# Node chunks handled in pairs with four buffers, and the target gather cut in three

## The chip, the cores and the metric

The kernel runs on one core of a Trainium2 chip. The metric is the device time of one execution in microseconds (us), the median of several runs. One further execution is profiled; all rows below come from it.

## The reference

Four graph layers over 100,000 nodes with 32 features and 25,000 edges; after each, x becomes the layer norm (over the 32 features, no scale or shift) of x plus the layer's output. Layer 0 propagates ten times over the edges, scaled by degrees; layers 1 and 2 are attention layers; layer 3 adds, at each target, the edge-weighted source rows.

```python
edge_index = jnp.stack([src, dst])
x = _layernorm(x + _L0_gnn_ref(x, src, dst), axis=-1)
x = _layernorm(x + _L1_gnn_ref(x, edge_index, w, fc_w, fc_b, bias), axis=-1)
x = _layernorm(x + _L2_gnn_ref(x, ..., src, dst, edge_type_86), axis=-1)
x = _layernorm(x + _L3_gnn_ref(x, edge_weight, edge_index, 100000), axis=-1)
```

A node that no edge touches needs none of the edge work: its row is normed, the mean-free attention bias `bc` is added, and it is normed again, each norm once more folded into a changed epsilon. The kernel does this for all 100,000 rows ("node stage") and later overwrites the rows that edges touch.

## The kernel before

The code is one block with a hand-written stream for each engine; the streams meet in semaphores. In order of time:

- **Histogram** (DVE lines 981 to 987, ScalarE `high_digits`, TensorE `count_group`, line 2405): node degrees are counted by one-hot matmuls. Meanwhile POOL gathers the source rows of x into XS: `gather_edges` (line 487) issues one indirect DMA for each of T = 196 columns of 128 edges.
- **Node table** written by SP (line 563). POOL waits for it and then gathers the degrees of each edge's source into SW (line 742, 196 columns) and, without a pause, the target rows of x into XD (line 743, 196 columns). XD is first read by DVE at line 1870, late in the kernel.
- **Node stage** (DVE `node_chunk`, line 1046; ScalarE `take_roots`, line 2171; SP `node_load`, `node_store`, `node_next`). The rows are cut into 20 chunks of 125 partitions by 40 rows of 32 features. Two buffers take turns. DVE does all of the arithmetic of a chunk but the two square roots: row sums, centring, squares, sums of squares, scaling, the bias, squares and sums again, scaling. ScalarE takes each root, for which DVE stops. SP stores a chunk, waits until the store has landed, and loads the chunk after next into the same buffer.
- **Rank stage** (DVE `rank_batch`, line 1092; TensorE `rank_transposes` and `rank_counts`, lines 2435 and 2451; ScalarE `copy_transposed`, line 2235): edges with a repeated source get ranks, four columns a batch. DVE comes to it when the degrees (`s_ns`) and all node stores (`s_nout`) have landed (lines 1228 and 1229). A batch is 16 and 4 transposes, 16 count matmuls and 32 matmuls of line 2467, with DVE and ScalarE in between.
- **Lists** (DVE from line 1640): POOL gathers list 0 from `full_d` (line 750), then, after a wait for the payload, the payload (line 754), then list 1 from list 0's sums (line 815), and then eight more rounds. TensorE has a single matmul or transpose now and then here (`carry`, `column_row`).
- After this come the attention and relation stages, which the change does not touch.

POOL carries out its stream in order: what stands ahead of a list gather delays it.

Of the kernel before, what the change touches and what calls it, by code (L numbers as in the profile page):

```python
# [5 lines left out]
ALU = mybir.AluOpType  # L6
ACT = mybir.ActivationFunctionType
# [61 lines left out]
def gnn_resnorm(nc, x, src, dst, etype, eweight, w1, fc_w, fc_b, bias1, w2, w_comp, w_self, A1w, A1b, A2w, A2b,  # L69
# [53 lines left out]
    with ctx:  # L123
# [183 lines left out]

        nsq = Y[:, 0:CR * D]
        nxs = (sb("nx", [P, CR * D])[:, :], YW[:, at + GT * P:at + GT * P + CR * D])
        assert at + GT * P + CR * D <= CW * D  # L310
        nr1 = roots[:, 0:CR]
        nsq3 = v3(nsq)
        dupay, drow = nxs[0][:, 0:CW * 4], nxs[0][:, CW * 4:CW * 4 + LW].bitcast(I32)
# [14 lines left out]
        s_const = sem("pool_constants_ready")  # L328
        s_cst2 = sem("masks_ready")
        s_ids = sem("node_indices_ready")  # L330
        s_slot = sem("ring_slot_ready")
# [4 lines left out]
        s_oh, s_ohi = sem("low_onehots_ready"), sem("high_onehots_ready")  # L336
        s_hidig, s_hfar = sem("digits_ready"), sem("high_distances_ready")
        s_ohu = sem("onehots_used")
# [23 lines left out]
        s_ri = sem("root_wanted")  # L362
        s_nin = [sem(f"node_chunk_loaded{b}") for b in range(2)]
        s_nok = sem("node_chunk_done")
# [57 lines left out]

        NODE_STEPS = 14
        ROWS_AHEAD, ROWS_BEHIND = 4, 10
        assert CH % 2 == 0 and NG == 7 * ROUNDS == 4 * (SINGLES - 1) + 1 and SINGLES <= 2 * ROUNDS
        single_groups = [range(4 * k, min(4 * k + 4, NG)) for k in range(SINGLES)]
# [59 lines left out]

        def gather_edges(pool, table, idx, dest, w, landed):

            for t in range(T):
# [31 lines left out]
        def _(sp):  # L521
# [46 lines left out]
            def node_load(c, b=0):  # L568
                sp.dma_start(nxs[b][0:NODE_P, :], node_rows(x, c)).then_inc(s_nin[b], 16)

            def node_store(c, b=0):
                sp.wait_ge(s_nok, c + 1)
                sp.sem_inc(s_tick[4], 1)
                sp.dma_start(node_rows(out, c), nxs[b][0:NODE_P, :]).then_inc(s_nout, 16)

# [11 lines left out]
            for b in range(2):  # L587
                node_load(b, b)
            with sp.Fori(0, CH // 2 - 1) as m:
                for b in range(2):  # L590
                    node_next(m * 2 + b, b)
            for b in range(2):
                node_next(CH - 2 + b, b, None)

# [119 lines left out]
        def _(pool):  # L714
# [200 lines left out]
        def _(dve):  # L915
# [54 lines left out]
            digits(srcf, a_s, b_s)  # L970
            dve.sem_inc(s_hidig, 1)

# [4 lines left out]
            st.wait()  # L977
            dve.sem_inc(s_cst2, 1)

# [65 lines left out]

            def node_chunk(n, b=0):

                x3, q3, m = v3(nxs[b])[0:NODE_P], nsq3[0:NODE_P], [nr1[0:NODE_P, :]]
                wide = lambda t: t.unsqueeze(2).to_broadcast([NODE_P, CR, D])
                dve.wait_ge(s_nin[b], n * 16 + 16)  # L1050
                dve.sem_inc(tick, 1)
                st.seq(V.tensor_reduce(m[0], x3, AX.X, ALU.add))
                st.seq(V.tensor_scalar(m[0], m[0], 1.0 / D, None, ALU.mult))
                st.seq(V.tensor_tensor(x3, x3, wide(m[0]), ALU.subtract))
                st.seq(V.tensor_tensor(q3, x3, x3, ALU.mult))
                st.seq(V.tensor_reduce(m[0], q3, AX.X, ALU.add))
                root()
                st.seq(V.reciprocal(m[0], m[0]))
                st.seq(V.tensor_tensor(x3, x3, wide(m[0]), ALU.mult))
                st.seq(V.tensor_tensor(x3, x3, mid(bc[0:NODE_P, :], CR), ALU.add))  # L1060
                st.seq(V.tensor_tensor(q3, x3, x3, ALU.mult))
                st.seq(V.tensor_reduce(m[0], q3, AX.X, ALU.add))
                root()
                st.seq(V.reciprocal(m[0], m[0]))
                st.do(V.tensor_tensor(x3, x3, wide(m[0]), ALU.mult))
                st.wait()
                dve.sem_inc(s_nok, 1)


            with st.loop(CH // 2, 2 * NODE_STEPS) as m:  # L1070
                for b in range(2):
                    node_chunk(m, b)

            st.do(V.memset(rhi[0], 0.0))
            st.do(V.memset(rlo[0], 0.0))
# [334 lines left out]
            def norm_chunk(tiles, i, sq_area=None):  # L1410
# [25 lines left out]
                st.wait()  # L1436
            nsquare, nroot = [0], [0]

# [363 lines left out]
            def unlisted_scale(i):  # L1802

                half, inv = roots[:, 0:RC], bank[2][:, 256:256 + RC]
                dve.wait_ge(s_sqr, i + 1)
                st.seq(V.tensor_reduce(half, v3(pairs[0][:, 0:RC * D]), AX.X, ALU.add))
                dve.sem_inc(s_rtw, 1)
                dve.wait_ge(s_rtr, i + 1)
# [356 lines left out]
        def _(act):  # L2165
# [18 lines left out]
            act.wait_ge(s_const, 13)  # L2184
            act.wait_ge(s_hidig, 1)

# [22 lines left out]

            node_kinds = ("first", "all")  # L2210
            take_roots(node_kinds, CH)

            nsquare, nroot = [0], [0]

# [59 lines left out]
            for i in range(ROUNDS):  # L2274
                half = roots[:, 0:RC]
                act.wait_ge(s_sqw, i + 1)
                A.activation(pairs[0][:, 0:RC * D], xn, ACT.Square).then_inc(s_sqr, 1)
                act.wait_ge(s_rtw, i + 1)
                A.activation(half, half, ACT.Sqrt, scale=ROOTS["first"][0] / D,
                             bias=eps_t["first"][:, 0:1]).then_inc(s_rtr, 1)  # L2280
# [115 lines left out]
        def _(pe):  # L2396
            M = nc.tensor
            tick = s_tick[3]
            pe.wait_ge(s_cst2, 1)

# [258 lines left out]
```

## Time and profile before

| what | value |
|---|---|
| median of 3 runs | 3752.72 us (3719.49 to 3765.47) |
| the profiled execution | 3761.33 us, of which the span from the first to the last instruction is 3759.6 us |
| busy, as a share of the span | DVE 55%, POOL 46%, PE 16%, ACT 15% |
| granted TensorE clock, mean | 0.551 of full speed |

A busy share is a mean over stages with different limits. No engine is near 100%: most of the span is some engine waiting for another, so each stage is to be read by itself. In the trace, PE is TensorE, DVE is VectorE, ACT is ScalarE, POOL is GpSimd and SP the sync engine; a bracket behind an instruction tells how long its engine had sat idle before it and what ended that, where "issue" is nothing that the profile shows and "remote" or "unknown" a sender that it does not know.

### The profile page before, as it was taken

What the parts mean: (1) busy time and instruction counts of PE and PEld (TensorE: products, weight loads), DVE (VectorE), ACT (ScalarE), POOL (GpSimd) and SP (SyncE); (2) the same over time, 40 slices, a digit from 0 to 9 for tenths busy, and PEclk for the clock granted to TensorE, in tenths of its full rate; (3) what the DMA queues carried; (4) which work ended last, traced back from release to release, by engine and by line L of the source; (5) the groups of instructions that cost most, each with busy time, mean ns of one, the idle gap of its engine ahead of it and who ended that gap; (6) DMA issues with size and microseconds to landing.
All of it is one profiled execution on the core that took longest, in us unless ns stands there. A gap on an engine that the chain in (4) does not pass through costs nothing. (4 is left out here: it accounts for less than half of the span.)

```text
span 3759.6 us, 24704 instructions
## 1 busy us (share of the span) xinstructions
PE 583.2 (16%) x3578; PEld 348.9 (9%) x3578; DVE 2058.4 (55%) x3755; ACT 574.6 (15%) x1342; POOL 1721.2 (46%) x1741
## 2 busy tenths in 40 slices
PE   1116600001181000000002022121033323000000
PEld 0003300000061000000002001010011112000000
DVE  2006778873078545553896625217555546767552
ACT  1007711110030000000002002132122212000000
POOL 6760077777600325555456661520223442244665
PEclk7558955555595555555556555555555555555555
DMA  5000022220000111222121110110000000110000
GB/s 170 13 12 0 0 84 72 73 75 13 12 0 0 46 20 14 25 28 43 52 53 22 47 8 5 49 41 0 4 4 4 5 5 4 41 14 5 8 8 7
DMA packets 100773, 101.68 MB, mean 27 GB/s; under 512 B 58048, under 2 KB 92528, under 8 KB 98808
## 3 DMA queue, kind: packets, MB, share of 16 engines
q0 software_dynamic: 53664, 20.91, 6.4%
q1 hardware_dynamic: 47064, 80.35, 5.9%
q14 instruction: 39, 0.32, 0.0%
q8 instruction: 6, 0.10, 0.0%
HBM read 38.06 MB, written 60.81 MB: 26 GB/s over the span
## 5 line engine op out<-in xcount | busy, mean ns | idle before, releaser
L490 POOL DMA_INDIRECT SW<-node_table,srci x196 | 220.2, 1124 | 266.2 <-DMA node_table<-RB 203.4
L883 POOL DMA_INDIRECT out_dram<-z4w,oidx x98 | 96.2, 982 | 472.3 <-ACT oidx L2380 442.6
L481 POOL DMA_INDIRECT out_dram<-ring,ridx x196 | 204.8, 1045 | 202.9 <-DVE ridx L2120 144.2
L986 DVE TENSOR_SCALAR YW<-YW,b_d 128x784 f16<-128x784 f16 x196 | 83.9, 428 | 283.7 <-remote 203.3
L490 POOL DMA_INDIRECT XD<-in_x_dram,xdi x196 | 197.5, 1008 | 62.6 <-issue 62.6
L490 POOL DMA_INDIRECT XS<-in_x_dram,xsi x196 | 186.6, 952 | 81.8 <-issue 62.3
L2413 PE MATMUL banks<-YW 128*128 128x392 f16 x784 | 159.7, 358 | 266.2 <-issue 173.5
L465 POOL DMA_INDIRECT cring<-sums_by_list,cidx x128 | 123.8, 968 | 121.4 <-issue 79.5
L465 POOL DMA_INDIRECT cring<-sums_by_edge,cidx x56 | 52.8, 943 | 272.7 <-DVE cidx L1535 250.6
L2178 ACT ACT_TABLE_LOAD x42 | 53.9, 1283 | 685.9 <-DVEq L1041 593.4
L2495 PE MATMUL banks<-tl,dcar 128*128 128x32 f32 (+1 forms) x14 | 4.4, 404 | 851.3 <-DVEq L1334 664.4
L764 POOL DMA_INDIRECT ring<-x_by_edge,aidx x96 | 96.1, 1001 | 66.7 <-issue 29.0
L764 POOL DMA_INDIRECT ring<-rgcn_table,aidx x56 | 61.2, 1093 | 111.9 <-DMA aidx<-rows 93.4
L883 POOL DMA_INDIRECT out_dram<-e4w,oidx x98 | 96.3, 983 | 29.8 <-issue 29.8
L2413 PEld LDWEIGHTS banks<-YW 128*128 128x128 f16 x784 | 76.0, 102 | 350.3 <-issue 310.4
L2060 DVE TENSOR_TENSOR pq<-banks,RB 128x128 f32<-128x128 f32 x49 | 14.1, 288 | 170.6 <-remote 90.9
L2605 PE MATMUL banks<-ident_h,xw 128*128 128x128 f16 x196 | 27.2, 288 | 458.8 <-ACT xg L2317 388.3
L1224 DVE COPY_PREDICATED YW<-banks,YW 128x2176 f32<-128x2176 int32 (+7 forms) x16 | 95.3, 5959 | 0.6
L2626 PE MATMUL banks<-w,xw 128*128 128x512 f16 x196 | 92.3, 626 | 0.0
L781 POOL DMA_INDIRECT attention_by_edge<-ring,aidx x48 | 47.1, 982 | 93.0 <-DMA ring<-YW 75.5
L2200 ACT ACTIVATE YW<-YW 128x1024 f16<-128x1024 f16 x49 | 51.8, 1057 | 246.3 <-remote 239.5
L800 POOL DMA_INDIRECT repeated_edges_by_src<-ring,aidx x64 | 72.0, 1125 | 30.9 <-issue 23.8
(606 smaller groups left out, 3404.0 us busy)
## 6 DMA issues: line engine op xcount, KB each, us to landing
nx<-in_x_dram SPq DMA_DIRECT2D x10, 625.0 KB
YW<-in_x_dram SPq DMA_DIRECT2D x10, 625.0 KB
out_dram<-nx SPq DMA_DIRECT2D x10, 625.0 KB
out_dram<-YW SPq DMA_DIRECT2D x10, 625.0 KB
sums_by_list<-RB SPq DMA_DIRECT2D x2, 1800.0 KB
sums_by_edge<-RB SPq DMA_DIRECT2D x1, 3528.0 KB, 9.8
sums_by_list<-RB SPq DMA_DIRECT2D x2, 1600.0 KB
XS<-in_x_dram,xsi POOLq DMA_INDIRECT x196
```

What stands on the lines that cost most here:

```text
L465: pool.indirect_dma_start(out=row, out_offset=None, in_=table, in_offset=off).then_inc(s_lland[v][h], 16)
L481: pool.indirect_dma_start(out=table, out_offset=off, in_=ring_row(h, j, w), in_offset=None, bounds_check=limit, oob_is_err=False).then_inc ...
L490: pool.indirect_dma_start(out=dest[:, t * w:(t + 1) * w], out_offset=None, in_=table, in_offset=bass.IndirectOffsetOnAxis(ap=idx[:, t:t + ...
L764: pool.indirect_dma_start(out=ring_row(h, j, D), out_offset=None, in_=table, in_offset=bass.IndirectOffsetOnAxis(ap=aidx[:, h, j:j + 1], a ...
L800: pool.indirect_dma_start(out=table, out_offset=bass.IndirectOffsetOnAxis(ap=aidx[:, h, j:j + 1], axis=0), in_=ring_row(h, j, w), in_offse ...
L883: pool.indirect_dma_start(out=out[:, :], out_offset=bass.IndirectOffsetOnAxis(ap=oidx[:, b, t:t + 1], axis=0), in_=oring[b][:, t * D:(t + ...
L986: V.tensor_scalar(oh_lo[0][:, j, :], iota_w, col(b_d), None, ALU.is_equal)
L1224: st.seq(V.copy_predicated(back(t3_[:, n:T, :]), back(bitp[:, n:T].unsqueeze(2).to_broadcast([P, T - n, w])), back(t3_[:, 0:T - n, :])))
L2178: A.activation(roots[:, :], roots[:, :], ACT.Sqrt, scale=ROOTS[kind][0] / D, bias=eps_t[kind][:, 0:1]).then_inc(s_dve, 1)
L2200: A.activation(oh_hi[b].rearrange("p j n -> p (j n)"), hi_far.rearrange("p j n -> p (j n)"), ACT.Relu, scale=-1.0, bias=1.0).then_inc(s_oh ...
L2413: last = M.matmul(bank[2 * k + h][:, 0:HH], oh_hi[b][:, j, k * P:(k + 1) * P], oh_lo[k][:, j, h * HH:(h + 1) * HH], start=False, stop=False)
L2626: M.matmul(bank[c][:, :], x16[:, b, c * P:(c + 1) * P], w16[:, 0:NB * D], start=True, stop=True).then_inc(s_msg, 1)
```

## The change

- **Node stage.** Chunks are handled in pairs: DVE does each step for both chunks of a pair before the next step. ScalarE squares the centred rows (into `node_sq`) as well as taking the roots. The division by 32 and the centring become one instruction, with the row sums and roots held in PSUM (`node_row`). Four chunk buffers lie in SW; the pair in use is picked by a register (`node_buf`), so that the body of the loop holds one pair and runs 10 times. SP keeps four loads going in turn. Since SW is used later by the rank stage, DVE waits for all stores ahead of clearing `rhi` and `rlo`.
- **Target gather.** Of the 196 columns of XD, 136 stay where they were, 44 are issued after list 0's gather, 16 after the payload's.
- **Semaphores.** Three semaphores of the start are merged into `s_ids` with counts 1, 2, 3, and the later users of `s_sqw`, `s_sqr`, `s_rtw`, `s_rtr` count from 2 x 20 on.

```diff
-        nxs = ...; nr1 = roots[:, 0:CR]
+        node_x = [spare[:, b * CR * D:(b + 1) * CR * D] for b in range(4)]
+        node_buf = lambda h, k: spare[0:NODE_P, bass.ds(h * (2 * CR * D) + k * (CR * D), CR * D)]
+        node_sq = (Y[0:NODE_P, 0:CR * D], nxs[1][0:NODE_P, :])
+        node_row = [bank[6 + b][0:NODE_P, 0:CR] for b in range(2)]
...
-        NODE_STEPS = 14
+        NODE_STEPS = 2 * (2 + 1 + 3 + 1 + 2)
+        XD_EARLY, XD_MID = 136, 180
...
                 node_store(c, b)
                 node_stored(c)
                 if n is not None:
-                    node_load(c + 2, b)
+                    sp.wait_ge(s_nin[b % 2], c * 8 + (32 - 8 * (b % 2)))
+                    node_load(c + 4, b)
...
-            gather_edges(pool, x[:, :], xdi, XD, D, s_xd)
+            gather_edges(pool, x[:, :], xdi, XD, D, s_xd, range(0, XD_EARLY))
...
             list_dma(pool, 0, n0, 0, 0, TW, full_d[:, :])
+            gather_edges(pool, x[:, :], xdi, XD, D, s_xd, range(XD_EARLY, XD_MID))
             pool.wait_ge(s_payw, 16)
...
             list_dma(pool, 1, n1, 0, 0, 4, pay_d[:, :])
+            gather_edges(pool, x[:, :], xdi, XD, D, s_xd, range(XD_MID, T))
             pool.wait_ge(s_ltabw[0], n0 * 16)
...
+            def node_pair(m, h):
...
+                for k in range(2):
+                    dve.wait_ge(s_nin[k], m * 32 + h * 16 + 16)
+                    dve.sem_inc(tick, 1)
+                    st.seq(V.tensor_reduce(row[k], x3[k], AX.X, ALU.add))
+                    st.seq(V.scalar_tensor_tensor(out=x3[k], in0=wide(row[k]), scalar=-1.0 / D, in1=x3[k],
+                                                  op0=ALU.mult, op1=ALU.add))
+                    dve.sem_inc(s_sqw, 1)
+                for k in range(2):
+                    squares_seen(k, 0)
+                    st.seq(V.tensor_reduce(row[k], q3[k], AX.X, ALU.add))
+                    dve.sem_inc(s_rtw, 1)
+                for k in range(2):
+                    roots_seen(k, 0)
+                    st.seq(V.reciprocal(row[k], row[k]))
+                    st.seq(V.tensor_tensor(x3[k], x3[k], wide(row[k]), ALU.mult))
+                    st.seq(V.tensor_tensor(x3[k], x3[k], mid(bc[0:NODE_P, :], CR), ALU.add))
+                    dve.sem_inc(s_sqw, 1)
+                for k in range(2):
+                    squares_seen(k, 1)
+                    st.seq(V.tensor_reduce(row[k], q3[k], AX.X, ALU.add))
+                    dve.sem_inc(s_rtw, 1)
+                for k in range(2):
+                    roots_seen(k, 1)
+                    st.seq(V.reciprocal(row[k], row[k]))
+                    st.seq(V.tensor_tensor(x3[k], x3[k], wide(row[k]), ALU.mult))
+                    dve.sem_inc(s_nok, 1)
+
+            with st.loop(CH // 4, 2 * NODE_STEPS) as m:
+                with st.loop(2, NODE_STEPS) as h:
+                    node_pair(m, h)
+
+            dve.wait_ge(s_nout, 16 * CH)
             st.do(V.memset(rhi[0], 0.0))
...
+            with act.Fori(0, CH // 4) as m:
+                with act.Fori(0, 2) as h:
+                    for phase, kind in enumerate(("first", "all")):
+                        for k in range(2):
+                            act.wait_ge(s_sqw, m * 8 + h * 4 + (2 * phase + k + 1))
+                            act.sem_inc(tick, 1)
+                            A.activation(node_sq[k], node_buf(h, k), ACT.Square).then_inc(s_sqr, 1)
+                        for k in range(2):
+                            act.wait_ge(s_rtw, m * 8 + h * 4 + (2 * phase + k + 1))
+                            act.sem_inc(tick, 1)
+                            A.activation(node_row[k], node_row[k], ACT.Sqrt, scale=ROOTS[kind][0] / D,
+                                         bias=eps_t[kind][0:NODE_P, 0:1]).then_inc(s_rtr, 1)
```

## Rows read from the trace of the kernel before

**Rows 1.** Busy time by stretch (columns in the first line)
```profile
core 0: us, PE busy (x) PEld busy (x) DVE busy (x) ACT busy (x) POOL busy (x), PEclk, DMA share, GB/s
23.00:273.00 250.00, 39.43 (x116) 12.68 (x116) 26.93 (x70) 30.46 (x77) 186.58 (x196) 0.54 0.26 71
299.00:456.00 157.00, 119.34 (x668) 63.22 (x668) 114.95 (x334) 140.78 (x361) 0.00 (x0) 0.98 0.00 0
880.00:1032.00 152.00, 21.60 (x76) 8.62 (x74) 3.26 (x10) 3.02 (x4) 103.08 (x110) 0.51 0.09 12
1345.00:1401.00 56.00, 2.76 (x8) 1.87 (x8) 35.63 (x125) 5.79 (x2) 0.13 (x1) 0.50 0.11 27
```
**Rows 2.** Line 490 by destination: ns min/median/max, then first and last start in us
```profile
L490 POOL DMA_INDIRECT XS<-in_x_dram,xsi x196: 940/944/1117, 23.7 to 271.7; - x196
L490 POOL DMA_INDIRECT SW<-node_table,srci x196: 940/947/2052, 476.0 to 757.7; - x196
L490 POOL DMA_INDIRECT XD<-in_x_dram,xdi x196: 940/944/2047, 759.4 to 1018.2; - x196
```
**Rows 3.** Timeline of PE in the rank stage: start, us, what, [idle before]
```profile
876.81 1.87 PE L2443 MATMUL banks<-ident_h,YW 128*128 128x128 f16 x16 [29.34 <-issue]
...
949.12 0.37 PE L2467 MATMUL banks<-SW 128*128 128x256 f16 x1 [3.13 <-issue]
...
1031.78 0.39 PE L2457 MATMUL banks<-YW 128*128 128x256 f16 x1 [0.33 <-issue]
...
1038.38 5.19 PE L2467 MATMUL banks<-SW 128*128 128x256 f16 x32 [1.35 <-ACT SW L2239]
```
**Rows 4.** Timeline of DVE in the rank stage
```profile
951.86 1.29 DVE L1109 TENSOR_TENSOR SW<-banks,SW 128x512 f16<-128x512 f32 x2 [43.95 <-issue]
1033.32 0.42 DVE L1116 SCALAR_TENSOR_TENSOR YW<-banks,YW 128x256 f32<-128x256 f32 x1 [80.17 <-remote]
...
1043.73 0.42 DVE L1116 SCALAR_TENSOR_TENSOR YW<-banks,YW 128x256 f32<-128x256 f32 x1 [2.57 <-PE banks L2467]
```
**Rows 5.** Timeline of POOL beside the node stage and the rank stage
```profile
483.47 1.43 POOL L490 DMA_INDIRECT SW<-node_table,srci  x1 [0.30 <-issue]
...
952.01 0.94 POOL L490 DMA_INDIRECT XD<-in_x_dram,xdi  x1 [0.30 <-issue]
```
**Rows 6.** Timeline of DVE: parts of the first node chunk, and the stage's end
```profile
480.85 1.49 DVE L1052 TENSOR_REDUCE roots<-nx 125x40 f32<-125x1280 f32 x1 [10.47 <-DMA nx<-in_x_dram]
...
484.11 1.49 DVE L1055 TENSOR_TENSOR YW<-nx 125x1280 f32<-125x1280 f32 x1
...
489.06 0.40 DVE L1058 RECIPROCAL roots<-roots 125x40 f32<-125x40 f32 x1 [1.94 <-ACT roots L2178]
...
496.23 0.40 DVE L1064 RECIPROCAL roots<-roots 125x40 f32<-125x40 f32 x1 [0.66 <-DVE roots L1062]
...
498.41 1.49 DVE L1052 TENSOR_REDUCE roots<-YW 125x40 f32<-125x1280 f32 x1 [0.26 <-DVE nx L1065]
...
844.05 0.23 DVE L1230 MEMSET RB<- 128x208 f32 x1 [5.85 <-DMA out_dram<-YW]
```
**Rows 7.** ScalarE's squares elsewhere, groups by line: busy us, mean ns
```profile
L2221 ACT ACTIVATE RB<-XS 128x896 f32<-128x896 f32 x7 | 6.6, 950 | 74.0 <-DVEq L1450 72.5 <-issue 1.4
```
**Rows 8.** Timeline of SP: second load, first store, next load
```profile
470.34 0.49 SPq L569 DMA_DIRECT2D YW<-in_x_dram  x1
498.45 0.29 SPq L574 DMA_DIRECT2D out_dram<-nx  x1
505.62 0.30 SPq L569 DMA_DIRECT2D nx<-in_x_dram  x1
```
**Rows 9.** Timeline of POOL: first payload issue, first issue of list 1
```profile
1400.87 0.94 POOL L465 DMA_INDIRECT cring<-payload,cidx  x1 [56.25 <-DVE cidx L1535]
...
1434.91 0.94 POOL L465 DMA_INDIRECT cring<-sums_by_list,cidx  x1 [14.37 <-DVE cidx L1535]
```
**Rows 10.** Timeline of DVE: a lone transpose's answer beside the gather
```profile
847.51 0.29 DVE L1175 TENSOR_REDUCE car<-banks 128x1 f32<-128x128 f32 x1 [0.66 <-PE banks L2473]
```

More of the change, by code:

```diff
@@ L362, in gnn_resnorm @@
         s_ri = sem("root_wanted")
-        s_nin = [sem(f"node_chunk_loaded{b}") for b in range(2)]
+        s_nin = [sem(f"node_chunk_of_pair_loaded{k}") for k in range(2)]
         s_nok = sem("node_chunk_done")
@@ L421, in gnn_resnorm @@
         s_msg, s_msgu = sem("basis_products_ready"), sem("basis_products_used")
-        NODE_STEPS = 14
+        NODE_STEPS = 2 * (2 + 1 + 3 + 1 + 2)
         ROWS_AHEAD, ROWS_BEHIND = 4, 10
-        assert CH % 2 == 0 and NG == 7 * ROUNDS == 4 * (SINGLES - 1) + 1 and SINGLES <= 2 * ROUNDS
+        XD_EARLY, XD_MID = 136, 180
+        assert CH % 4 == 0 and NG == 7 * ROUNDS == 4 * (SINGLES - 1) + 1 and SINGLES <= 2 * ROUNDS
         single_groups = [range(4 * k, min(4 * k + 4, NG)) for k in range(SINGLES)]
@@ L485, in dma_pass, with gather_edges @@
                                                     in_offset=off).then_inc(s_land[h], 16)
-        def gather_edges(pool, table, idx, dest, w, landed):
-            for t in range(T):
+        def gather_edges(pool, table, idx, dest, w, landed, columns=range(T)):
+            for t in columns:
                 pool.indirect_dma_start(out=dest[:, t * w:(t + 1) * w], out_offset=None, in_=table,
@@ L584, in node_next @@
                 if n is not None:
-                    node_load(c + 2, b)
-            for b in range(2):
-                node_load(b, b)
[L589 to L593, printed above, removed]
+                    sp.wait_ge(s_nin[b % 2], c * 8 + (32 - 8 * (b % 2)))
+                    node_load(c + 4, b)
+            for b in range(4):
+                if b >= 2:
+                    sp.wait_ge(s_nin[b % 2], 16)
+                node_load(b, b)
+            with sp.Fori(0, CH // 4 - 1) as m:
+                for b in range(4):
+                    node_next(m * 4 + b, b)
+            for b in range(4):
+                node_next(CH - 4 + b, b, None)
             def fetch_moves(n, idx, dest, moved_s, landed_s, k=0, ahead_of_last=None):
@@ L970, in _ @@
             digits(srcf, a_s, b_s)
-            dve.sem_inc(s_hidig, 1)
+            dve.sem_inc(s_ids, 1)
             dve.wait_ge(s_const, 13)
@@ L977, in _ @@
             st.wait()
-            dve.sem_inc(s_cst2, 1)
+            dve.sem_inc(s_ids, 1)
             with dve.Fori(0, NG) as i:
@@ L1044, in root @@
                 dve.sem_inc(tick, 1)
[L1046 to L1067, printed above, removed]
@@ L1070, in _, with squares_seen, roots_seen @@
-            with st.loop(CH // 2, 2 * NODE_STEPS) as m:
-                for b in range(2):
-                    node_chunk(m, b)
+            wide = lambda t: t.unsqueeze(2).to_broadcast([NODE_P, CR, D])
+            def node_pair(m, h):
+                x3 = [v3(node_buf(h, k)) for k in range(2)]
+                q3 = [v3(node_sq[k]) for k in range(2)]
+                row = node_row
+                def squares_seen(k, phase):
+                    dve.wait_ge(s_sqr, m * 8 + h * 4 + (2 * phase + k + 1))
+                    dve.sem_inc(tick, 1)
+                def roots_seen(k, phase):
+                    dve.wait_ge(s_rtr, m * 8 + h * 4 + (2 * phase + k + 1))
+                    dve.sem_inc(tick, 1)
+                for k in range(2):
+                    dve.wait_ge(s_nin[k], m * 32 + h * 16 + 16)
+                    dve.sem_inc(tick, 1)
+                    st.seq(V.tensor_reduce(row[k], x3[k], AX.X, ALU.add))
[21 more added lines that the diff above has]
+                    dve.sem_inc(s_nok, 1)
@@ L2184, in _ @@
             act.wait_ge(s_const, 13)
-            act.wait_ge(s_hidig, 1)
+            act.wait_ge(s_ids, 2)
             def high_digits(i, b, later=True):
@@ L2208, in _ @@
             high_digits(NG - 1, 0)
-            node_kinds = ("first", "all")
-            take_roots(node_kinds, CH)
-            nsquare, nroot = [0], [0]
+            with act.Fori(0, CH // 4) as m:
[10 more added lines that the diff above has]
+                                         bias=eps_t[kind][0:NODE_P, 0:1]).then_inc(s_rtr, 1)
+            nsquare, nroot = [2 * CH], [2 * CH]
             def norm_acts(t, areas, between=None, both=False):
@@ L2275, in _ @@
                 half = roots[:, 0:RC]
[L2276 removed]
+                act.wait_ge(s_sqw, 2 * CH + i + 1)
                 A.activation(pairs[0][:, 0:RC * D], xn, ACT.Square).then_inc(s_sqr, 1)
[L2278 removed]
+                act.wait_ge(s_rtw, 2 * CH + i + 1)
                 A.activation(half, half, ACT.Sqrt, scale=ROOTS["first"][0] / D,
@@ L2398, in _ @@
             tick = s_tick[3]
-            pe.wait_ge(s_cst2, 1)
+            pe.wait_ge(s_ids, 3)
             for c in range(4):
```

20 lines of the change are left out of this document (9 added, 11 removed).

## The prediction

> **What bounds the kernel now.** The page's first part shows that no engine is full, so I cut the span into stretches and asked for each engine's busy time in them [rows 1]. The reader is to compare the second column of numbers, PE's. Between 299 and 456 us POOL is idle and PE does 668 matmuls in 157 us, 4.3 per us. In the stretch before it the same loop of line 2413 runs beside a gather of POOL: 116 matmuls in 250 us, 0.46 per us. Between 880 and 1032 us, the first rank batch beside the target gather, it is 76 in 152 us, 0.50 per us. PE's clock was granted at 0.54 and 0.51 there, the lower level of 1.2 GHz, and near 2.4 GHz in between, but a halved clock is no ninefold loss: beside a steady stream of POOL's indirect DMAs, PE crawls.
>
> Next I read POOL's line 490 [rows 2]. Degrees and targets are one stream of 392 issues from 476.0 to 1018.2 us; it ends at 1018.2 + 0.9 = 1019.1. Then PE's timeline [rows 3]: it reaches the rank stage at 876.81, does one matmul per 2 to 3 us, and only about 1031 comes back to its pace. DVE, who waits for these results, ends the first batch from 1033.32 on and the second ten us later [rows 4]. So from 877 to 1033 the kernel waits neither for DVE nor for the nodes but for the gather to end; PE's answer came 1033.3 - 1019.1 = 14.2 us behind it. This is the place to watch: the node stage, which sets when DVE gets there, ends at 844.05 [rows 6] and has slack behind it.
>
> **The gather, part by part.** Early columns fall from 392 to 196 + 136 = 332. One issue is 0.94 and 0.30 of pause, rounded up to 1.25 us [rows 5]. 195 steps of that are 243.8; the degrees took 757.7 - 476.0 = 281.7, so 37.9 more. The longer issues stand beside DVE instructions that read two tensors in SBUF: 1.43 beside lines 1054 and 1055 [rows 5, 6]; beside line 1109, which reads one from PSUM, POOL keeps 0.94 [rows 4, 5]. A chunk takes 498.41 - 480.85 = 17.56 us and has six such instructions, so 16 chunks have 96: 0.39 each. The changed chunk reads its row values from PSUM, which leaves one (the bias): 20 x 0.39 = 7.8. Bounds: nothing, and 80 x 0.39 = 31 if a PSUM source counted too; I take 7.8, by line 1109. The target gather's own surplus is 258.8 - 243.8 = 15.0, of which 78 us beside chunks explain 10.3; 4.7 belong to DVE's work ahead of the rank stage and stay. The early part then ends at 476.0 + 331 x 1.25 + 7.8 + 4.7 + 0.9 = 903.2 and the first batch at 917.4: 115.9 us earlier.
>
> **Is DVE there in time?** A pair has 14 wide instructions of 1.49 and 4 reciprocals of 0.40: 22.5. What is left of the old chunk beside 9 x 1.49, 1.0 of small ones (two reciprocals and a short product) and 2.6 of root waits is 0.56 in 12 gaps, 0.05 each; 18 gaps give 0.9. Eight meetings with ScalarE and two with loads cost between nothing and 0.66, the plain root wait [rows 6]: a pair is 23.4 to 30.0, I take 27. The squares removed from DVE are hidden on ScalarE: 0.95 for 896 elements [rows 7] is 1.36 for 1280, beside 2.98 of DVE's work on the other chunk; without that cover each would cost its 1.36. The first root of a chunk waits 1.94 - 0.66 = 1.28 longer than the second [rows 6]; even one such surplus in each phase, 2.6 per pair, lies within the slack below. Two loads issued together had landed 10.5 us after the second [rows 6, 8], so a pair's four transfers need some 21, under 27. The stage ends at 480.9 + 270 = 751; the last two stores, one after the other at 505.62 - 498.45 = 7.17 [rows 8], the first one reciprocal and one wide instruction earlier, land at 763, a microsecond of clearing follows. DVE is 80 us earlier than 844.05. PE starts 876.81 - 844.05 = 32.8 later, at 797, 106 before the gather ends. So the pairs themselves are worth little: each could be 10 us longer, at no cost. What they save on DVE the gather swallows, but for its fewer lengthened issues.
>
> **The moved columns.** Every one of the 60 costs its issue. The 44 stand between list 0's gather and the payload's, where POOL is idle 56.25 us [rows 9]: 0.3 + 55.0, and 3.9 if ten meet such a DVE instruction, delay the payload by 2.9 (0 to 15). Behind them wait the payload's trip count and, behind its gather, list 1. In this stretch PE has 8 matmuls [rows 1]; at the crawl of 152 / 76 = 2.0 each they would cost 16, but a lone transpose beside the gather answered in 0.66 [rows 10], so I take nothing. The last 16 take 20.3 where POOL had 14.37 idle [rows 9]: 5.9 more ahead of list 1's gather. Together 8.8 are given back. The late XD is first read much later and costs nothing. The three merged semaphores keep their order; nothing.
>
> **Sum.** -115.9 + 8.8 = -107.1 on the span of 3759.6: 3652.5, with 1.7 around it 3654.2. The profiled execution lies 8.6 above the median of the runs, so against that median: 3646. If PE takes as long to recover as after the first gather (272.6 to at most 299, [rows 1, 2]), 12 us more; with the other upper bounds 3690, with all lower ones 3629.
>
> **Rivals.**
> *First-pass code, not the gather.* PE could be slow because it runs the rank loop's code for the first time; then the stall keeps its length after DVE's arrival and the gain is 80 - 8.8 = 71: 3681. For it: the crawl ends within the first two batches. Against it: the loop of line 2413 crawled for 250 us and then ran ninefold faster with the same code [rows 1]. The Trainium skill ("Runtime: NRT & Kernel Launch", Instruction fetch mechanics) has each engine's code refilled by DMA in blocks, with a stall where a branch leaves the window; by that rule a transfer of code beside the gather would be the cause and this rival's time would hold, and these rows speak against it.
> *The node stage gets no shorter*, because DVE waits for ScalarE or SP at each step. Then all old lengthenings stay: 20.6 chunks x 6 x 0.39 = 48 in place of 7.8, the gather ends at 943.5 and the gain is 75.6 - 8.8 = 67: 3686.
> *Slower: node transfers throttle the gather.* The same bytes move in 270 us instead of 356. If a gather issue takes P us while the stage lasts, 275 / P columns are through at 751 and the rest follow at 1.25. From P = 2.13 the gain is gone; at 2.88, twice the old mean of 1.44, the first batch ends 33 later and with the 8.8 the kernel is 42 slower: 3795. For it: four buffers keep more transfers in flight. Against it: the old stage's issues are 0.94 beside running loads and stores and grow only beside DVE's two-source instructions [rows 2, 5]. The Trainium skill ("DMA: Bandwidth & Descriptors", Queues, rings and completion order) lets every DMA engine take turns between queues a packet at a time, by which a gather's packet waits for the node packet ahead of it; no row here shows what that adds to an issue.
>
> **How the numbers follow.** Forecast 0.66, code 0.10, no shorter stage 0.06, throttled gather 0.11, something unforeseen 0.07. The predicted 3646 is the first's. A range of 3625 to 3706 takes in it nearly whole and the next two: 0.80. Two per cent is 75 us, about what a measurement tells from no change: below 3678 lie 0.60 of the forecast, a third of the next two, some of the rest: faster 0.67; slower by over 2% needs P near 4: 0.06; within 2%: 0.27.
>
> **What would show it.** Right: the last early XD issue near 902 and not 1018; the rank stage's first line 1116 some 14 us behind it; the payload at most a few us behind where DVE asks; the node stage over near 751 with DVE's pairs near 27 and PE idle after it as before. Wrong: PE crawling on after 903 (code), issues over 1.3 us beside the whole node stage (throttling), or the list stages longer by tens of us with PE's answers late beside the 44 columns.

## The result and the profile after: slower by 2.2%

The changed kernel takes 3828.93 us, median of 10 runs (3813.28 to 3848.23), the kernel before 3747.75 (10 runs, 3719.49 to 3765.47): ratio 1.0223, 95% interval 1.0189 to 1.0257. It is slower, clear of the noise; whether by more than 2% the interval leaves open. The profiled execution after has a span of 3839.8 us, 80.2 above the 3759.6 before. Forecast were 3646 us.

First POOL's gathers, grouped by destination (ns min/median/max of one issue, then first and last start in us), beside [rows 2], and then the list gathers:

```profile
L493 POOL DMA_INDIRECT SW<-node_table,srci x196: 942/947/2167, 476.1 to 729.1; - x196
L493 POOL DMA_INDIRECT XD<-in_x_dram,xdi x196: 943/947/2171, 730.4 to 1510.0; - x196
L468 POOL DMA_INDIRECT cring<-sums_by_edge,cidx x56: 942/947/1021, 1284.2 to 1364.5; - x56
L468 POOL DMA_INDIRECT cring<-payload,cidx x16: 942/947/948, 1471.1 to 1489.9; - x16
L468 POOL DMA_INDIRECT cring<-sums_by_list,cidx x128: 942/947/1827, 1511.2 to 1820.6; - x128
```

The degrees took 729.1 - 476.1 = 253.0 us, as forecast (281.7 before): 1.30 us per issue in place of 1.44. The timeline has the last early target column at 914.5, where some 902 were forecast. So the gather did get shorter. But list 0 begins at 1284.2, 21.3 later than before (1262.9 in its timeline); from there to the payload it is 186.9 us where it was 138.0 (1400.87 in [rows 9]), 48.9 more; from the payload to list 1 it is 40.1 where it was 34.0, 6.1 more. These three make 76.3 of the 80.2.

VectorE's timeline in the node stage (start, length, line, [idle before it]) shows the first: the first pair, one from the middle, and one behind the gather's end.

```profile
481.17 1.50 DVE L1073 TENSOR_REDUCE banks<-SW 125x40 f32 x1 [10.64 <-DMA SW<-in_x_dram]
...
493.16 0.42 DVE L1083 RECIPROCAL banks<-banks 125x40 f32<-125x40 f32 x1 [0.26 <-issue]
...
509.25 1.50 DVE L1073 TENSOR_REDUCE banks<-SW 125x40 f32 x1 [0.86 <-DVE SW L1094]
...
570.01 1.50 DVE L1073 TENSOR_REDUCE banks<-SW 125x40 f32 x1 [13.20 <-issue]
571.54 1.49 DVE L1074 SCALAR_TENSOR_TENSOR SW<-banks,SW 125x1280 f32 x1
578.41 1.49 DVE L1073 TENSOR_REDUCE banks<-SW 125x40 f32 x1 [5.38 <-issue]
...
594.54 0.42 DVE L1083 RECIPROCAL banks<-banks 125x40 f32<-125x40 f32 x1 [2.71 <-issue]
...
635.81 1.50 DVE L1073 TENSOR_REDUCE banks<-SW 125x40 f32 x1 [7.61 <-issue]
...
934.76 0.42 DVE L1083 RECIPROCAL banks<-banks 125x40 f32<-125x40 f32 x1 [2.69 <-issue]
...
939.41 0.42 DVE L1083 RECIPROCAL banks<-banks 125x40 f32<-125x40 f32 x1 [0.26 <-DVE SW L1085]
...
952.06 1.50 DVE L1073 TENSOR_REDUCE banks<-SW 125x40 f32 x1 [1.13 <-issue]
...
978.52 1.49 DVE L1073 TENSOR_REDUCE banks<-SW 125x40 f32 x1 [0.83 <-DVE SW L1094]
...
1015.95 0.48 DVE L1102 MEMSET SW<- 128x512 uint32 x1 [11.80 <-DMA out_dram<-SW]
```

The first pair takes 509.25 - 481.17 = 28.1 us, and so do the last ones (26.5), all as forecast. The pair from 570.01 takes 65.8. Every meeting has an idle time in front of it whose end the profile calls "issue". The slow pace begins in the second pair and ends between 934.76 and 939.41, some 24 us behind the gather's last issue. The stage ends at 1016 in place of 751. What an "issue" is here, the sequencer's own rows tell (line 1080, VectorE's signal to ScalarE; all of the stage, and the slow part):

```profile
L1080 DVEq EVENT_SEMAPHORE  x20: 21/701/1398, 491.1 to 988.7; - x20
L1080 DVEq EVENT_SEMAPHORE  x10: 700/701/1398, 588.9 to 869.6; - x10
L1063 DVEq ALU_OP  x15: 4/691/701, 591.0 to 890.6; - x15
```

A semaphore increment of 21 ns takes 700, register arithmetic 691: nobody is awaited, VectorE's own instructions are handled one per 0.70 us or a multiple of it. An instruction of 1.49 us hides two such steps, so a run of wide ones shows no gap; a meeting of three or four short ones costs 2 to 4 us. It is like the crawl of TensorE [rows 3], of which the timeline of the kernel before has these two matmuls beside the gather, 2.80 us or four such steps apart, each weight load 1.40 ahead of its matmul:

```profile
962.48 0.27 PE L2443 MATMUL banks<-ident_h,YW 128*128 128x128 f16 x1 [2.53 <-issue]
965.28 0.27 PE L2443 MATMUL banks<-ident_h,YW 128*128 128x128 f16 x1 [2.53 <-issue]
```

Not every engine falls to it. ScalarE's register arithmetic in the same node stage stays at 35 ns:

```profile
L2242 ACTq ALU_OP  x30: 35/35/35, 484.5 to 992.6; - x30
```

VectorE's slow pace stands again in the list code beside the 44 moved columns (issued from 1365.7 to 1419.5):

```profile
1366.55 0.25 DVE L1627 SCALAR_TENSOR_TENSOR zr<-zr,RB,y 128x32 f32<-128x32 f32 x1 [0.24 <-DVE zr L1627]
...
1375.63 0.25 DVE L1627 SCALAR_TENSOR_TENSOR zr<-zr,RB,y 128x32 f32<-128x32 f32 x1 [1.96 <-issue]
...
1394.87 0.24 DVE L1651 TENSOR_SCALAR tl<-zr,tm 128x32 f32<-128x32 f32 x1 [6.52 <-issue]
1401.48 0.42 DVE L1659 TENSOR_TENSOR prods<-RB,banks 128x256 f32<-128x256 f32 x1 [6.37 <-issue]
```

The question for the experiments: VectorE ran the old node code for 356 us beside the same gather without this. What brings it on?

### The profile page after: what moved, and what is told of

Its sections match the earlier page's. It is cut to its first block, busy times and chain, and to the rows that moved or that the text cites. A ratio compares the mean times of both kernels' runs of the same rounds, so it can differ in the third digit from the quotient of the medians.

```text
span 3839.8 us, 24803 instructions
## 1 busy us (share of the span) xinstructions
PE 566.4 (15%) x3578; PEld 346.6 (9%) x3578; DVE 1993.9 (52%) x3695; ACT 622.2 (16%) x1382; POOL 1698.9 (44%) x1741
## 4 chain that ended last, share of the span: by engine, by line
DVE 21%; issue 18%; another core or an unknown queue 7%; PE 4%; DVEq 4%; ACT 4%; POOL 3%; DMA 2%; ACTq 0%; POOLq 0%; SPq 0%
DVE YW L1252 2%; POOL ring L772 1%; POOL cring L468 1%; DMA cring<-sums_by_list,cidx 1%; PE banks L2664 1%; DVEq L2165 1%; DVE YW L1372 1%; DVE SW L2165 1%; ACT xw L2379 1%; DVE RB L1252 1%; DVE roots L1482 1%; ACT xw L2382 1%; DVE banks L1475 1%; PE banks L2612 1%
## 5 line engine op out<-in xcount | busy, mean ns | idle before, releaser
L493 POOL DMA_INDIRECT SW<-node_table,srci x196 | 191.7, 978 | 265.6 <-DMA node_table<-RB 203.4
L2643 PE MATMUL banks<-ident_h,xw 128*128 128x128 f16 x196 | 26.7, 284 | 457.0 <-ACT xg L2355 388.1
L1073 DVE TENSOR_REDUCE banks<-SW 125x40 f32 x20 | 29.9, 1495 | 111.2 <-issue 96.2
```

## The experiments

Runs of one set share their chip and their runs of the kernel before; chips differ by a per cent, so each result stands beside the median of before from its own set, and a ratio is given with its 95% interval where a run was timed.

### First set: too many instructions in all, or this code?

`split_only`, the old node stage with the gather cut in three:

```diff
-            gather_edges(pool, x[:, :], xdi, XD, D, s_xd)
+            gather_edges(pool, x[:, :], xdi, XD, D, s_xd, range(0, 136))
...
+            gather_edges(pool, x[:, :], xdi, XD, D, s_xd, range(136, 180))
...
+            gather_edges(pool, x[:, :], xdi, XD, D, s_xd, range(180, T))
```

> The kernel before with nothing but the target gather cut in 136, 44 and 16 columns. The node stage is the old one (17.6 us a chunk). Theory A (beside a stream of indirect DMAs all engines together get only so many instructions through; above about 3 per us every one of them drops to about 0.70 us per instruction): the node stage stays as it was and ends near 844, the early gather ends near 945, the first rank batch comes near 958, 75 us earlier; but the 44 columns behind list 0 slow VectorE's instructions there as in the changed kernel, and the payload's gather loses some 49 of that again, the last 16 columns 6: about -20, 3728 us. Theory B (only the pair's own code, register-addressed and in two nested loops, is slow beside the gather): the same node stage and gather, but the 44 columns cost what was forecast, 3 us: about -67, 3681 us.

Measured: 3684.32 us against 3711.77, ratio 0.9891 (0.9822 to 0.996). Node chunks stay at 17.6 to 18.1 us, the last early column is issued at 944.5, list 0 begins at 1180.4 (82.5 earlier), but from there to the payload it is 183.3 us, 45.3 more than before. So the price of the 44 columns has nothing to do with the node stage's new code: beside untouched list code they cost a microsecond each.

`unrolled`, the pairs written out:

```diff
-            with st.loop(CH // 4, 2 * NODE_STEPS) as m:
-                with st.loop(2, NODE_STEPS) as h:
+            for m in range(CH // 4):
+                for h in range(2):
                     node_pair(m, h)
```

(and the same for ScalarE's two loops.)

> The changed kernel with the ten pairs written out for VectorE and ScalarE, so that no address and no wait of the node stage is worked out in a register: some 61 VectorE instructions per pair become about 36. Theory A: the demand falls back under 3 per us, pairs take 27 to 30 us beside the gather, the node stage ends near 765, the early gather near 903, the first rank batch near 918 (140 us earlier than in the changed kernel); the 44 columns behind list 0 still cost some 49: about 3690 us. Theory B: the same node stage, and 3 in place of 49 for the 44 columns: about 3646 us. If the pairs still take over 45 us, neither register nor count is the cause.

Measured: 3662.93 us against 3711.77, ratio 0.9881 (0.9826 to 0.9936), 3.3% under the changed kernel by the two ratios. VectorE is at its own pace (line 1080 at 21 ns throughout, chunks' first step from 480.9 to 745.4), though SP now has the 0.70 us: its line 580 has a median of 700 ns between 530 and 745. List 0 to payload: 170.8, 32.8 more than before. Both theories had foreseen the node stage.

`pe_incs` and `pe_loop`, before with TensorE, idle there, made busy behind each node chunk:

```diff
+            with pe.Fori(0, CH - 1) as c:
+                pe.wait_ge(s_nok, c + 1)
+                for _ in range(24):
+                    pe.sem_inc(tick, 1)
```

(`pe_loop`: one increment and an empty loop of 12 rounds.)

> The kernel before, in which idle TensorE adds 24 semaphore increments after each node chunk but the last (some 28 instructions in 17.6 us, 1.6 per us more); VectorE's code is untouched. Theory A: VectorE falls to about 0.70 us per instruction beside the gather though nothing of its own has changed, chunks take 30 to 57 us instead of 17.6, and the kernel is over 100 us slower than before. Theory B: chunks stay at 17.6 us and the time within 10 us of before.

> As the run with TensorE's semaphore increments, but the 28 instructions per chunk are an empty loop of 12 rounds, which is register arithmetic and branches, with one increment. Theory A with any instruction as the unit: as slow as with the increments. Theory A with semaphore increments as the unit: chunks stay at 17.6 us. Theory B: also 17.6 us.

Measured: 3691.66 and 3715.56 us (one run each) against 3711.77; the chunks' first steps run from 481.1 to 819.8 and from 480.7 to 819.1, as before (480.85 in [rows 6] to 819.3): 17.6 to 18 us each, where theory A, an allowance that all engines share, had 30 to 57. It falls as stated; beside a gather as fast as the changed kernel's it was not tried.

### Second set: VectorE's own count, or its loops and registers?

`dve_incs` (before) and `unrolled_incs` (written-out pairs), both with

```diff
                 st.seq(V.reciprocal(m[0], m[0]))
+                for _ in range(2):
+                    dve.sem_inc(tick, 1)
```

behind each step; `no_ticks`, the changed kernel with

```diff
                     dve.wait_ge(s_sqr, m * 8 + h * 4 + (2 * phase + k + 1))
-                    dve.sem_inc(tick, 1)
```

at the three waits of the pair; `two_pairs`, the changed kernel with

```diff
             with st.loop(CH // 4, 2 * NODE_STEPS) as m:
-                with st.loop(2, NODE_STEPS) as h:
+                for h in range(2):
                     node_pair(m, h)
```

> The kernel before, with two semaphore increments for which nobody waits behind 11 of VectorE's steps in each node chunk: VectorE's 35 instructions per chunk become 57, in the old loop and with the old static addresses. That TensorE's extra instructions changed nothing has felled the shared allowance; theory A2 is an allowance for each engine by itself: beside the gather an engine that asks for more than some 2.0 instructions per us (VectorE's old chunk asks 1.9, the changed pair's first pass 2.2 to 2.4) falls to about 0.70 us each. A2: about 2.9 per us are asked, VectorE falls to the slow pace, chunks take 35 us or more in place of 17.6 and the kernel is over 100 us slower than before. Theory B (the pair's nested loop or its register-addressed buffers): chunks grow by 0.1 us per increment, to about 20 us, node stage over near 885, and the time within 30 us of before.

> The written-out pairs, with two semaphore increments for which nobody waits behind each of VectorE's 18 steps of a pair: 39 instructions per pair become 75, still without a register or a loop. A2: the slow pace is back, pairs take 45 us or more in place of 28, the node stage ends past 950 and the time is 100 us or more above the written-out version. Theory B: pairs take 28 plus 36 times 0.1, some 31 us, node stage over near 810 and the time within 20 us of the written-out version.

> The changed kernel without the ten increments per pair that follow VectorE's waits: 61 instructions per pair become 51, nested loops, register addresses and ScalarE's part stay. A2: 1.9 per us are asked, as much as the old chunk, and pairs stay near 28 us: node stage over near 765, some 100 us faster than the changed kernel. Theory B: the pairs still take 45 to 70 us beside the gather.

> The changed kernel with one loop of five rounds whose body holds two pairs, on VectorE and ScalarE: buffers have fixed addresses and each wait counts with one register. Theory B with the nested loop or the register address as cause: pairs near 28 us, node stage over near 765. A2: VectorE still has some 55 instructions per pair, 2.0 per us: at the edge; pairs between 28 and 60 us.

Measured, one run each, against 3712.25: 3749.43, 3828.04, 3737.15 and 3767.57 us. The first step of the chunks by its line, with first and last start; in `dve_incs` for one of its two buffers (the other's last is 19.8 later):

```profile
L1052 DVE TENSOR_REDUCE roots<-nx x10: 1485/1486/1486, 480.6 to 842.4; 125x40 f32<-125x1280 f32 x10
```

in `unrolled_incs`:

```profile
L1073 DVE TENSOR_REDUCE banks<-SW x20: 1495/1496/1496, 480.4 to 1008.2; 125x40 f32<-125x1280 f32 x20
```

in `no_ticks`:

```profile
L1070 DVE TENSOR_REDUCE banks<-SW x20: 1494/1495/1496, 480.8 to 915.1; 125x40 f32 x20
```

and in `two_pairs`:

```profile
L1073 DVE TENSOR_REDUCE banks<-SW x20: 1494/1495/1496, 481.3 to 957.6; 125x40 f32<-125x1280 f32 x20
```

`dve_incs` issues 2.8 VectorE instructions per us beside the gather, more than the changed pair ever does, and its chunks take 19.8 to 20.7 us throughout: theory A2 falls. (`no_ticks` decides nothing on A2: by its trace a pair has 55 to 59 instructions and not 51, which is over A2's edge of 2.0 per us, and most of its pairs take 52 to 58 us.) `unrolled_incs` crawls (78 us a pair) without a loop or a register, `two_pairs` (mostly 60 to 63) without a register address: theory B falls too. Neither theory fits all four runs. What does, stands in POOL's rows. The mean distance of the degree issues, (last - first) / 195, is 1.445 us in before and 1.57 in `dve_incs`, where VectorE does not crawl; 1.30 in the changed kernel, and 1.29 to 1.32 in the three that crawl; 1.35 in `unrolled`, where SP crawls and VectorE does not. The count is not out of the matter, though: `unrolled_incs` differs from `unrolled` by 36 increments per pair alone (74 instructions of VectorE in place of 38), and with them VectorE crawls. A slow VectorE in turn lengthens fewer of POOL's issues, so these distances alone do not tell cause from effect; the next runs set the pace directly.

### Third set: POOL's pace

`sbuf_rows`, one line of the changed kernel:

```diff
-        node_row = [bank[6 + b][0:NODE_P, 0:CR] for b in range(2)]
+        node_row = [cring[0:NODE_P, b, 0:CR] for b in range(2)]
```

`after_paced` (changed kernel; not in the source gather) and `before_paced` (before, all three gathers), in `gather_edges` behind each issue:

```diff
+                pool.wait_ge(s_pace, paced[0])
+                pool.memset(ring[:, 0, 0:128], 0.0).then_inc(s_pace, 1)
+                paced[0] += 1
```

where the wait is for the memset before (in the runs of before the semaphore is `s_tick[0]`), and one more wait stands behind the last gather; `before_paced2` has 256 in place of 128.

> The changed kernel with the row sums and roots of the node pairs in SBUF instead of PSUM; loops, register addresses and instruction counts stay. The runs so far felled the count of instructions and the pair's code as causes; what goes with the slow pace in all ten traces is POOL's own pace: mean distance of gather issues between 476 and 750 us 1.44 to 1.58 where VectorE is not slowed, 1.29 to 1.32 where it is, 1.34 where only SP is. Theory C: something behind each issue takes about 1.39 us; at 1.25 us per issue a pile grows, and while it is there every other engine gets an instruction only about every 0.70 us. VectorE's instructions with two sources in SBUF held POOL back, the PSUM rows took that brake away. C: eight such instructions per pair bring the distance back to about 1.40, pairs take 28 us, node stage over near 765, early gather near 925, first rank batch near 940, and with the 45 lost again beside the 44 columns the kernel is near 0.988 of before. Rival (loops or register addresses in the pair after all): pairs still take 45 to 70 us and the time stays near 1.02 of before.

> The changed kernel with one POOL memset of 128 x 128 floats behind each issue of the degree and target gathers (not of the source gather), which nobody reads: it only spreads the issues, to some 1.45 to 1.55 us. PSUM rows, loops and registers stay. C: no pile, so pairs near 28 us, node stage over near 765; TensorE no longer crawls beside the gather either, so the rank stage runs from near 800 and ends near 930 while the early gather runs to about 970; list 0 some 200 us earlier than in the changed kernel; about 3620 us or less. Rival (PSUM operands slow VectorE beside the gather by themselves): pairs still 45 to 70 us, and each of the 332 issues 0.2 later: over 3850 us.

> The kernel before with the same memset behind each issue of all three gathers, the source gather beside the histogram too; nothing else. C: the histogram, now 11 us per group beside the gather, runs at its full pace and ends near 220 to 250 instead of 456; the degree gather then starts when the source gather ends, near 320 instead of 476; the node stage ends near 610, the rank stage runs at full pace beside the target gather, list 0 comes 250 us or more earlier than in the kernel before: near 3450 us. Rival (the pace has nothing to do with it): 588 issues 0.2 us longer each, the kernel 80 to 110 us slower.

> As the run before, with a memset of 128 x 256 floats, about 0.1 us longer each. C: the same full pace of the other engines, the gathers' ends 20 us (source) and 40 us (degrees and targets) later; within 60 us of the run with 128 floats. Rival: another 60 us slower.

`sbuf_rows`: 3740.63 us against 3748.59, ratio 0.9986 (0.9955 to 1.0018), where the changed kernel has 1.0223. Its degree gather and its line 1080, by line:

```profile
L493 POOL DMA_INDIRECT SW<-node_table,srci x196: 942/947/1950, 476.2 to 778.4; - x196
...
L1080 DVEq EVENT_SEMAPHORE  x20: 21/21/21, 491.2 to 731.8; - x20
```

and VectorE's timeline from the middle of the stage:

```profile
562.32 1.49 DVE L1073 TENSOR_REDUCE cring<-SW 125x40 f32 x1 [0.83 <-DVE SW L1094]
...
572.75 0.40 DVE L1083 RECIPROCAL cring<-cring 125x40 f32<-125x40 f32 x1 [0.26 <-DVE cring L1079]
...
589.06 1.49 DVE L1073 TENSOR_REDUCE cring<-SW 125x40 f32 x1 [1.13 <-issue]
```

302.2 / 195 = 1.55 us per issue, and a pair of 589.06 - 562.32 = 26.7 us beside the gather, with the same loops, registers and instruction count as the pair of 65.8. The pairs are as theory C had them, the size is not: C had 1.40 us per issue and 0.988 of before. And list 0 to payload is 184.3 us, so the 44 columns cost their 46 still.

`after_paced`: 3718.97 us (one run). The row values are in PSUM again, and most pairs take 26.7 us; only between 564 and 636 does the slow pace come back (two pairs of 35 and 39). PSUM as such is not the cause, and this run changes POOL's stream alone. The time lies 99 us above C's 3620. By line, the degree gather and the signal to ScalarE:

```profile
L496 POOL DMA_INDIRECT SW<-node_table,srci x196: 946/953/2268, 476.7 to 757.2; - x196
...
L1088 DVEq EVENT_SEMAPHORE  x20: 21/21/724, 492.2 to 754.9; - x20
```

The 200 us forecast for list 0 became 116 (1168.2 against 1284.2): with 0.22 us of memset the issues stand 1.34 us apart in the median, at the edge, and the counting line of the rank stage, 1152 here, runs from 908.3 to 1051.6, 143 us, where behind the gather it took 113 in the kernel before (1033.3 in [rows 4] to 1146.3).

`before_paced`: 3737.53 us, ratio 0.9996 (0.9961 to 1.0031), nothing gained where C had forecast 3450: 1.43 us per source issue, the histogram ends hardly earlier (node stage from 456.9). `before_paced2`: 3632.74 us (one run; the lowest of the 19 of before is 3722.99), 105 below `before_paced`, where C had expected the two within 60. With 0.33 us of memset the source issues stand 1.64 apart, and from 25 to 245 us PE does 798 matmuls, 3.6 per us where [rows 1] have 0.46; the node stage begins at 243.9 in place of 480.85. The source gather by its line:

```profile
L492 POOL DMA_INDIRECT XS<-in_x_dram,xsi x196: 953/981/2232, 24.0 to 344.1; - x196
```

and the busy time by stretch, with the columns of [rows 1]:

```profile
25.00:245.00 220.00, 144.44 (x798) 75.71 (x798) 182.40 (x423) 172.88 (x442) 194.75 (x279) 0.95 0.29 88
...
740.00:1006.00 266.00, 142.62 (x851) 92.62 (x851) 86.53 (x335) 37.16 (x50) 205.74 (x321) 0.63 0.08 10
```

Theory C holds in its direction, but its one edge at 1.39 us for all engines does not: VectorE's node code runs freely at 1.445 in the kernel before, TensorE's histogram crawls at 1.43 and its rank stage at 1.45 is still slowed (851 matmuls in 266 us).

### Fourth set: the 44 columns, and a kernel that beats both

`mid_paced` is `sbuf_rows` with the memset of 256 behind the 44 columns alone:

```diff
+                if columns == range(XD_EARLY, XD_MID):
+                    pool.wait_ge(s_pace, paced[0])
+                    pool.memset(ring[:, 0, 0:256], 0.0).then_inc(s_pace, 1)
+                    paced[0] += 1
```

`best256` and `best384` are `sbuf_rows` with a memset of 256 and 384 behind every issue of all parts, without the `if`.

> The kernel with the row values in SBUF, and a memset of 128 x 256 floats behind each of the 44 columns of the target gather that stand behind list 0's gather; the other columns as they were. Theory C (the slow pace comes from POOL's 1.25 us issues wherever they stand): VectorE's instructions beside these columns stay at their own pace; POOL needs 44 x 1.45 = 64 us where it had 51 to 56 idle, so the payload comes some 10 us later than without the 44, not 46: about 35 us faster than with unspaced columns, near 0.990 of before. Rival (the 44 columns cost what they cost because POOL is busy, or because list code does not stand indirect DMAs beside it): the payload is as late as in the run without spacing, or 9 us later, and the time the same or longer.

> The row values in SBUF and the memset of 128 x 256 floats behind every issue of all three gathers and all parts. C: histogram at full pace, node stage from 244 with pairs of 27 us, over near 515; degrees landed near 650, rank stage from 680 on, early target columns over near 840, list 0 near 1010 to 1060, against 1262.9 in the kernel before: 3540 us, between 3500 and 3610. Rival: spacing helps the histogram alone, and list 0 is no earlier than in the kernel before with all issues spaced (1126): 3610 or more.

> As the run before with 128 x 384 floats, about 0.1 us more per issue. In the kernel before with 256 floats the rank stage still took 268 us beside the target gather at 1.445 us per issue, where it takes 113 alone: C with a larger price for TensorE: at about 1.55 the rank stage runs at its own pace, which gives back the 50 us that the longer gathers take; within 40 us of the run with 256 floats.

Measured: `mid_paced` 3665.85 us against 3707.7, ratio 0.99 (0.984 to 0.9959), as theory C had it. Its list gathers:

```profile
L469 POOL DMA_INDIRECT cring<-sums_by_edge,cidx x56: 938/944/997, 1199.4 to 1278.5; - x56
L469 POOL DMA_INDIRECT cring<-payload,cidx x16: 940/944/950, 1345.6 to 1364.3; - x16
```

List 0 to payload is 146.2 us: 8.2 above before, not 46. Between 1285 and 1344 us the register and semaphore instructions of VectorE's sequencer take 40 ns in the median and 211 at most; beside the unspaced columns of `sbuf_rows` (1290 to 1336) the median is 700. POOL works longer on the columns (64 us) and the kernel is faster.

`best256`: 3459.18 us, ratio 0.935 (0.9282 to 0.9419). `best384`: 3461.54 us, ratio 0.9356 (0.9291 to 0.9421). Both beat both kernels by more than 5% and come in below C's 3500 to 3610 us; list 0 begins at 997.4 and 995.0. The rank stage by the busy time of its stretch in `best256`:

```profile
700.00:880.00 180.00, 114.50 (x868) 85.11 (x868) 90.55 (x347) 40.14 (x53) 134.06 (x209) 0.78 0.07 10
```

and in `best384`:

```profile
756.00:875.00 119.00, 92.01 (x868) 77.68 (x865) 100.34 (x353) 39.22 (x52) 106.47 (x154) 0.96 0.07 11
```

The same 868 matmuls take 180 us beside issues 1.45 us apart and 119 beside issues 1.55 apart (median; the means over the rank stage are 1.48 and 1.56). The clock was granted at 0.78 and 0.96, but PE's busy time, in which a slower clock shows, differs by 22.5 of these 61 us alone; nor does the clock's full range of two explain a ninefold crawl as in [rows 1]. What the wider spacing gives to TensorE it takes from POOL: the two tie.

## Why the prediction was wrong, point by point

- **"Beside a steady stream of POOL's indirect DMAs, PE crawls."** Right as a reading, too narrow as a rule: VectorE and SP fall to it too, and it hangs on the stream's pace. I had both halves before me: in [rows 2] the degree issues are 1.445 us apart, in the target part beside the rank stage 1.25, and took the first for a loss.
- **The gather's early part, -115.9.** Its mechanism held: PSUM rows took the lengthening away, the degrees took 253.0 us, the last early issue came at 914.5 where 902 was forecast. The Trainium skill ("SBUF — State Buffer", SBUF: two separate sides) describes a port pair that VectorE and GpSimd share, which a VectorE instruction with two SBUF inputs holds to its end against a GpSimd operation that reads SBUF. The runs agree, the mean degree issue being 978 ns in the changed kernel and 1208 in `sbuf_rows`. Part of that difference is the changed kernel's slower VectorE; in `after_paced`, with PSUM rows and most pairs at full pace, it is 1024.
- **"Eight meetings with ScalarE and two with loads cost between nothing and 0.66 ...: a pair is 23.4 to 30.0, I take 27."** This step failed, and with it the end of the stage at 751 and "each could be 10 us longer, at no cost". The pair is 28.1 us at first, 26.7 in `sbuf_rows`; but my own gain in the step before, the lengthenings taken away, set POOL to the pace at which VectorE gets one instruction per 0.70 us. Most pairs grew to 66 to 71 us, 39 to 44 more, over the slack of 10, and the stage ended 171.9 us later than before (1015.95 against 844.05). With no gather left, the rank stage then ran at its own pace, so list 0 was only 21.3 late: all of the 115.9 was given back, and 21.3 more.
- **The 44 columns "delay the payload by 2.9", and "I take nothing" for the crawl.** This failed by the same cause: 48.9, and 8.2 with the columns spaced. Asked was only what TensorE's eight matmuls there would lose; VectorE, with 125 instructions in 56 us in [rows 1], was not asked.
- **The last 16 columns, "5.9 more".** Measured were 6.1.
- **Rivals.** The code's first pass would have let the stall follow VectorE's arrival; instead the first pass of the pair is the fast one, and the same loop goes at 26.7 us once the rows are moved. By the Trainium skill ("Runtime: NRT & Kernel Launch", Instruction fetch mechanics) a branch out of the window costs a stall; VectorE crawls in `unrolled_incs` without any branch in its node stage, so these runs do not put the crawl there. "The node stage gets no shorter" has the outcome in its title and not its cause: it kept the old lengthenings. The slower rival, a throttled gather, looked at the wrong victim: POOL's issues became faster, and the engines beside it slower.
- **The sum.** -115.9 + 8.8 was forecast; it came to +21.3 up to list 0, +48.9 to the payload, +6.1 to list 1 and +3.9 behind it. No rival had two steps fail by one cause, and slower by over 2% had a chance of 0.06.

## What to carry to other kernels

When a long stream of indirect DMAs runs beside other engines, ask what paces it: if the mean distance of its issues is over their unhindered distance, something is braking it, and the kernel may live by that brake. Before a change speeds such a stream up, look at what the engines beside it do where it already runs unhindered (here TensorE's 0.46 matmuls per us), for every engine and not only the one that crawls now. A cheap instruction between the issues can be worth more than any issue saved: here a memset of 0.33 us behind each of 588 issues took the kernel with SBUF rows from 0.9986 of before to 0.935.

## What the hardware showed that was not expected

At a mean of about 1.25 to 1.32 us between indirect DMAs of 128 rows, VectorE, SP and TensorE fall to one instruction per 0.70 us or a multiple in these traces. Not all do so together: ScalarE's sequencer keeps its pace (128 ns at most between 570 and 880 us in the changed kernel), and so does VectorE's beside the crawling histogram of the kernel before (63 ns at most). At 1.44 VectorE's old node code is untouched, at 1.57 even with two thirds more instructions in it, and TensorE's rank stage needs about 1.55. TensorE asks for most: in `best384` its rank stage has 868 matmuls and about as many weight loads in 119 us, and VectorE with written-out pairs was spared at 38 instructions per pair and not at 74. That the edge goes by how much an engine asks for fits all this, but no run set out to show it.

The slow pace starts tens of us into the stream (in the second pair, 40 us after the first issue; pair one was at full pace) and outlasts it: by 24 us after the 332 issues here, by 14.2 in the kernel before. That something piles up at the unhindered pace and is worked off afterwards is argued from this, not shown. It is not the gathered rows: in the changed kernel's trace the last transfer of POOL's queue ends at 917.4, 2.9 us behind the last issue, and VectorE stays slow for some 20 us more. Neither the count of VectorE's instructions alone (`dve_incs`) nor the loops and registers of its code (`unrolled_incs`) bring the slow pace on, but where the 0.70 us comes from, and whether it would be the same with other row sizes, stays open. So does where VectorE's edge lies: `after_paced`, 1.34 in the median and 1.44 in the mean, had pairs of both kinds, and the kernel before, 1.445 in the mean, none that was slow.
